# Moving a neighbour softmax into the feed-forward phase of the image before

**Profiler page.** One profiled execution on the slowest core, in us unless ns is written; L12 is line 12 of the kernel. 1 busy time (PEld: TensorE's weight loads), 2 busy tenths in 40 slices (PEclk: granted clock), 3 DMA queues, 4 the chain that ended last, 5 costly groups with the idle time before them and its releaser, 6 DMA issues. The chain is left out here.

```text
span 2402.4 us, 33360 instructions
## 1 busy us (share of the span) xinstructions
PE 2050.9 (85%) x12138; PEld 1194.6 (50%) x12138; DVE 1641.1 (68%) x2763; ACT 1342.0 (56%) x2665; POOL 168.0 (7%) x213
## 2 busy tenths in 40 slices
PE   0799979899789998989868998788978999878897
PEld 0322256588432235669723224467964322545795
DVE  3778864756678886377568898556765789746566
ACT  0678732544578853265457875244645787424464
POOL 1000010300100001020010000021010000102001
PEclk9999979988789997989888999898876799889887
DMA  5300000001130000000131000000004000000010
GB/s 172 85 1 1 1 1 1 1 1 27 32 81 1 1 1 1 1 1 1 27 80 33 1 1 1 1 1 1 27 14 99 1 1 1 1 1 1 1 27 27
DMA packets 15350, 45.40 MB, mean 19 GB/s; under 512 B 5222, under 2 KB 6887, under 8 KB 14536
## 3 DMA queue, kind: packets, MB, share of 16 engines
q1 hardware_dynamic: 15180, 43.17, 6.9%
HBM read 22.98 MB, written 6.29 MB: 12 GB/s over the span
## 5 line engine op out<-in xcount | busy, mean ns | idle before, releaser
L659 ACT ACTIVATE arena<-ps 128x1024 f32<-128x1024 f32 x384 | 386.5, 1025 | 58.4 <-PE ps L569 55.3
L585 PE MATMUL ps<-arena 128*32 128x512 f32 x1536 | 371.2, 605 | 0.0
L585 PE MATMUL ps<-arena,ones 128*32 128x512 f32 x1536 | 371.1, 605 | 0.0
L344 DVE SCALAR_TENSOR_TENSOR arena<-arena,lepew 128x1024 f32<-128x1024 f32 x288 | 357.8, 1279 | 2.6
L640 ACT ACTIVATE arena<-ps 128x512 f16<-128x512 f32 x512 | 281.9, 601 | 102.1 <-PE ps L559 95.2
L559 PE MATMUL ps<-arena,query_stack 96*128 96x512 f16 x768 | 250.4, 418 | 44.6 <-DVE partial_max L702 34.3
L702 DVE TENSOR_REDUCE partial_max<-ps 128x1 f32<-128x512 f32 x256 | 176.6, 690 | 108.5 <-PE ps L559 105.7
L569 PE MATMUL ps<-query_stack,arena 97*128 97x512 f16 x768 | 204.9, 390 | 4.8 <-ACT query_stack L644 4.8
L559 PEld LDWEIGHTS ps<-arena,query_stack 96*128 96x128 f16 x768 | 64.7, 103 | 257.7 <-DVE partial_max L702 96.7
L585 PEld LDWEIGHTS ps<-arena 128*32 128x32 f32 x1536 | 73.3, 110 | 195.9 <-issue 187.4
L1260 PEld LDWEIGHTS ps<-centering,x_image 96*128 96x128 f32 x768 | 121.5, 235 | 55.3 <-DVE arena L1425 35.2
(11 more groups left out here) (214 smaller groups left out, 3832.8 us busy)
## 6 DMA issues: line engine op xcount, KB each, us to landing
arena<-arena SPq DMA_DIRECT2D x72, 128.0 KB, 2.3
arena<-in_x SPq DMA_DIRECT2D x20, 384.0 KB, 6.3
x_image<-in_x SPq DMA_DIRECT2D x4, 1536.0 KB, 9.4
out<-x_image SPq DMA_DIRECT2D x16, 384.0 KB, 3.0
dft_second<-in_tf SPq DMA_DIRECT2D x1, 3168.0 KB, 16.9
query_stack<-arena SPq DMA_DIRECT2D x36, 64.0 KB, 2.0
idft_first<-in_ui SPq DMA_DIRECT2D x1, 2112.0 KB, 15.5
arena<-arena SPq DMA_DIRECT2D x12, 170.0 KB, 3.1
```

The source lines that it names most:

```text
L344: return dve.scalar_tensor_tensor(out=dst, in0=src, scalar=w, in1=dst, op0=ALU.mult, op1=ALU.add)
L585: ins = pe.matmul(acc(c, g), w, m.e[:, (2 * r + g % 2) % 4, c * CH:(c + 1) * CH], start=rr == 0, stop=rr == PER_HEAD - 1)
L659: act.activation(m.e[:, T % 4, :], slot(T), ACT.Exp).then_inc(s["exped"], 1)
```

**Starting point.**

| what | value |
| --- | --- |
| time, median of 3 | 2399.65 us (2397.34 to 2421.55) |
| profiled execution, its own time | 2404.19 us |
| its span | 2402.4 us |
| TensorE busy | 2050.9 us, 85% |
| VectorE busy | 1641.1 us, 68% |
| ScalarE busy | 1342.0 us, 56% |
| GpSimd busy | 168.0 us, 7% |
| mean granted TensorE clock | 0.893 of full |
| `dft_second` load, once | 3168 KB, 16.9 us from issue to landing |

**Reference program.**

```python
x_samp = x.reshape(B, C, hh, R, ww, R).mean(axis=(3, 5))
x_unfold = x.reshape(B, C, hh, R, ww, R).transpose(0, 2, 4, 3, 5, 1).reshape(B, nn_, R * R, C)
...
distribution = jnp.einsum('bhdn,bhnm->bhdm', v, attn).reshape(B, C, hh, ww)
samp_unfold = unfold3(x_samp)
dmat = jnp.einsum('bnpc,bckn->bnpk', x_unfold, samp_unfold) * dist_scale
dmat = jax.nn.softmax(dmat, axis=-1)
feat_unfold = unfold3(distribution)
feature = jnp.einsum('bnpk,bckn->bnpc', dmat, feat_unfold)
out = feature.reshape(B, hh, ww, R, R, C).transpose(0, 5, 1, 3, 2, 4).reshape(B, C, H, W)
out = out + lepe
out = jnp.einsum('oc,bchw->bohw', proj_w, out) + proj_b[None, :, None, None]
```

**Patch.** The pooled image, its logits and the softmax of the next image are computed one image ahead. Pooling moves into the spectral block, the softmax into the last feed-forward block, as the stages `near_*` beside the eight steps; for the first image both run in the setup. The turned probabilities rest in `m.near`, 102 rows of the 4096 words of the second DFT table `m.tf`, which is therefore loaded anew in each convolution block. The mask is added by a matrix product in bfloat16 instead of by VectorE, and all logits use one PSUM bank. To free PSUM banks, the feed-forward block has one bank for its transposes in place of two and two banks for the up products in place of three, which leave PSUM in three copies in place of one. The distribution block keeps the windows and the output products, with four output banks.

```diff
+        m.near = m.tf.rearrange("p k r -> p (k r)")[0:WIN, 0:N]
+def near_logits(pe, m, p_near, g):
+    if g >= 1:
+        pe.wait_ge(s["exped"], 4 * g)
+    pe.matmul(four_rows(near_bank(m)), m.ident16, m.mask16.rearrange("p (a w) -> p a w", a=1).broadcast_to([128, 4, WIN]),
+              start=True, stop=False)
+    for r in range(4):
+        q = 4 * g + r
+        ins = pe.matmul(near_bank(m)[:, r * WIN:(r + 1) * WIN], m.xn[0:C, q * 128:(q + 1) * 128],
+                        m.samp[:, q * SPW:q * SPW + WIN], start=False, stop=r == 3)
+    ins.then_inc(s["logits"], 1)
+def near_shift(dve, m, p_near, g):
+    dve.wait_ge(s["logits"], g + 1)
+    dve.tensor_reduce(m.rowv[:, w:w + 4], four_rows(near_bank(m)), AX.X, ALU.max, negate=True).then_inc(s["lowest"], 1)
+    dve.wait_ge(s["lowest"], g + 1)
+    dve.tensor_scalar(m.rowv[:, w:w + 4], m.rowv[:, w:w + 4], C ** -0.5, None, ALU.mult).then_inc(s["shifted"], 1)
+def near_exp(act, m, p_near, g):
+    act.wait_ge(s["shifted"], g + 1)
+    if g >= 3:
+        act.wait_ge(s["turned"], g - 2)
+    for r in range(4):
        ...
+        act.activation(m.probs[g % 3][:, w], near_bank(m)[:, w], ACT.Exp, scale=C ** -0.5,
+                       bias=m.rowv[:, c:c + 1], accum_out=m.rowv[:, c2:c2 + 1]).then_inc(s["exped"], 1)
+def near_invert(dve, m, p_near, g):
    ...
+    dve.reciprocal(m.rowv[:, w:w + 4], m.rowv[:, w:w + 4]).then_inc(s["inverted"], 1)
+def near_scale(pool, m, p_near, g):
    ...
+    pool.tensor_tensor(p, p, m.rowv[:, w:w + 4].rearrange("p (a w) -> p a w", w=1).broadcast_to([128, 4, WIN]),
+                       ALU.mult).then_inc(s["probs"], 1)
+def near_turn(pe, m, p_near, g):
    ...
+        ins = pe.transpose(near_turned(m)[:, r * 128:(r + 1) * 128], m.probs[g % 3][:, r * WIN:(r + 1) * WIN], m.ident)
+    ins.then_inc(s["turned"], 1)
+def near_keep(act, m, p_near, g):
+    act.wait_ge(s["turned"], g + 1)
+    act.activation(m.near[:, g * CH:(g + 1) * CH], near_turned(m), ACT.Copy).then_inc(s["kept"], 1)
@@ setup_phase: for the first image, one after the other on each engine
+            for i in range(NEAR + 1):
+                if i < NEAR:
+                    near_exp(act, m, p_near, i)
+                if i >= 1:
+                    near_keep(act, m, p_near, i - 1)
@@ norm_ffn_phase, ScalarE, step i of the last block
                         root(n - 1)
                         square(n)
                         lay(n - 3)
+                    if near(i - 1):
+                        near_exp(act, m, p_near, i - 1)
+                    if near(i - 3):
+                        near_keep(act, m, p_near, i - 3)
                     if kind == "ffn":
                         leave_down(i - DOWN)
                         leave_up(i - UP)
@@ norm_ffn_phase, TensorE, step i
+                    if near(i - 3):
+                        near_turn(pe, m, p_near, i - 3)
                     if kind == "ffn":
                         down(i - DOWN)
                         up(i - UP)
+                    if near(i):
+                        near_logits(pe, m, p_near, i)
@@ norm_ffn_phase, leave_up
-                act.activation(up16[g % 2], up_banks, ACT.Copy).then_inc(s["up"], 1)
+                for t in range(HT):
+                    q = HT * g + t
+                    act.wait_ge(s["up_mm"], q + 1)
                    ...
+                    act.activation(up16[g % 2][:, t * CH:(t + 1) * CH], up_bank(q), ACT.Copy).then_inc(s["up"], 1)
@@ conv_phase
+        @block.sync
+        def _(sp):
+            sp.dma_start(m.tf, second_table).then_inc(p_table.by_name["loaded"], 16)
@@ spectral_phase, TensorE and VectorE
+            pe.wait_ge(p_table.by_name["loaded"], 16)
             turn(0)
...
+                if b in (4, 6):
+                    pool_half(dve, m, p_next, b // 2 - 2)
@@ distribute_phase, TensorE after the change
+            sums(0)
+            sums(1)
+            filtered(0)
+            filtered(1)
+            window(0)
+            for g in range(G):
+                if g + 1 < G:
+                    window(g + 1)
+                spread(g)
+                if g + 2 < G:
+                    filtered(g + 2)
```

More of the change, by code:

```diff
@@ L51 @@
 FILTER_LATER = 6
+NEAR = LOW // 4
 ARENA = 25104
@@ L123, in setup_phase @@
     parts = m.biasr.rearrange("p f (i c) -> p f i c", i=2)
-    loads += [(bnr, d["bn2r"]), (ones_raw, d["biasl"]), (bias, d["ribias"])]
+    od += 2 * H2
+    negmask = m.arena[:, od:od + WIN]
+    loads += [(bnr, d["bn2r"]), (ones_raw, d["biasl"]), (bias, d["ribias"]), (negmask, d["negmask"])]
     with nc.Block() as block:
@@ L146, in _ @@
             pool.sem_inc(s["eps"], 1)
+            for g in range(NEAR):
+                near_scale(pool, m, p_near, g)
         @block.vector
@@ L170, in _ @@
             link(dve.tensor_copy(m.biasl, ones_raw))
+            link(dve.tensor_copy(m.ident16, m.ident))
+            link(dve.tensor_copy(m.mask16, negmask))
+            dve.sem_inc(s["mask"], 1)
             for band in range(3):
@@ L199, in _ @@
                 norm_ahead(dve, m, p_next, j)
-            dve.wait_ge(p_next.by_name["normed"], NCH)
+            for i in range(2):
+                pool_half(dve, m, p_next, i)
+            for g in range(NEAR):
+                near_shift(dve, m, p_near, g)
+                near_invert(dve, m, p_near, g)
         @block.scalar
@@ L214, in setup_phase @@
     p_next.clear()
+    p_near.clear()
 def chunk_statistics(dve, m, image, j):
@@ L281, in norm_ahead, with pool_half @@
                       ALU.mult).then_inc(p_next.by_name["normed"], 1)
+def pool_half(dve, m, p_next, i):
+    s = p_next.by_name
+    dve.wait_ge(s["normed"], NCH * (i + 1) // 2)
+    v = m.xn[0:C, i * N // 2:(i + 1) * N // 2].rearrange("p (a two) -> p a two", two=2)
+    t = m.pair_sums[:, i * N // 4:(i + 1) * N // 4]
+    dve.tensor_tensor(t, v[:, :, 0], v[:, :, 1], ALU.add).then_inc(s["half_pooled"], 1)
+    dve.wait_ge(s["half_pooled"], 2 * i + 1)
+    t2 = t.rearrange("p (a two b) -> p a two b", two=2, b=LOW)
+    u = m.quad_sums[:, i * NQ // 2:(i + 1) * NQ // 2].rearrange("p (a b) -> p a b", b=LOW)
+    dve.tensor_tensor(u, t2[:, :, 0, :], t2[:, :, 1, :], ALU.add).then_inc(s["half_pooled"], 1)
+    dve.wait_ge(s["half_pooled"], 2 * i + 2)
+    rows = slice(1 + i * LOW // 2, 1 + (i + 1) * LOW // 2)
+    dve.tensor_scalar(m.samp.rearrange("p (a b) -> p a b", b=SPW)[:, rows, 1:1 + LOW], u, 0.25, None, ALU.mult)\
+       .then_inc(s["pooled"], 1)
@@ new lines, in near_bank, with near_turned, four_rows @@
+def near_bank(m):
+    return m.ps[:, 6 * CH:6 * CH + 4 * WIN]
+def near_turned(m):
+    return m.ps[0:WIN, 3 * CH:4 * CH]
+def four_rows(ap):
+    return ap.rearrange("p (r w) -> p r w", r=4)
+def near_logits(pe, m, p_near, g):
+    s = p_near.by_name
+    if g >= 1:
[7 more added lines that the diff above has]
+    ins.then_inc(s["logits"], 1)
@@ new lines, in near_turn @@
+def near_turn(pe, m, p_near, g):
+    s = p_near.by_name
+    pe.wait_ge(s["probs"], g + 1)
+    if g >= 1:
+        pe.wait_ge(s["kept"], g)
+    for r in range(4):
+        ins = pe.transpose(near_turned(m)[:, r * 128:(r + 1) * 128], m.probs[g % 3][:, r * WIN:(r + 1) * WIN], m.ident)
+    ins.then_inc(s["turned"], 1)
+def near_keep(act, m, p_near, g):
+    s = p_near.by_name
+    act.wait_ge(s["turned"], g + 1)
+    act.activation(m.near[:, g * CH:(g + 1) * CH], near_turned(m), ACT.Copy).then_inc(s["kept"], 1)
@@ L420, in attention_phase @@
     ks, vs = ([(kind, j) for j in range(NCH)] for kind in "kv")
-    groups = ks + vs[:4] + [("q", j) for j in range(NQ // CH)] + vs[4:] + [("t", j) for j in range(NT // 4)]
+    groups = ks + [("q", j) for j in range(NQ // CH)] + vs + [("t", j) for j in range(NT // 4)]
     kq = [g for g, (kind, _) in enumerate(groups) if kind in "kq"]
-    banks = [g if g < 12 else g - 8 if g < 14 else (g - 14) % 4 for g in range(len(groups))]
-    banks[8:12] = range(4)
+    banks = [g if g < NCH else g % 4 for g in range(len(groups))]
     samp = m.samp[:, :].rearrange("p (a b) -> p a b", b=SPW)
@@ L436, in released @@
             eng.wait_ge(s["high"], g + 1)
[L438 to L447, removed]
     def project(pe, g):
@@ L739, in close_sums @@
                 dve.tensor_copy(m.avs[h][:, 0:CH], m.ps[:, 4 * CH:5 * CH]).then_inc(s["summed0"], 1)
-            for i, g in enumerate(kq):
+            for g in kq:
                 rest(dve, g)
-                if i in (1, 3):
-                    pool_half(dve, link, i // 2, s["pooled"])
             for M in range(EARLY // NCH):
@@ L792, in distribute_phase, with out_bank @@
     s = ph.by_name
-    G = LOW // 4
+    G = NEAR
     dist = m.dist.rearrange("p (a b) -> p a b", b=SPW)
[L795 to L798, removed]
     windows = [m.vt_flat[0:WIN, 2 * CH + i * 4 * C:2 * CH + (i + 1) * 4 * C] for i in range(4)]
+    OUT = (0, 1, 6, 7)
     def bank(b, p=128, w=CH):
         return m.ps[0:p, b * CH:b * CH + w]
[L804 to L808, removed]
+    def out_bank(g):
```

(131 more changed lines are left out.)

78 lines of the change are left out of this document (37 added, 41 removed).

**After the run.** New time over old: 1.0785, so slower.

The changed kernel takes 2596.97 us (median of 4, 2583.31 to 2609.34) against 2405.65 us of the kernel before in the same comparison: a ratio of the means of 1.0785, 95% interval 1.069 to 1.0881. It is slower by about 8%, more than twice as much as forecast. The profiled executions have spans of 2581.6 and 2402.4 us, a difference of 179.2 us.

What follows compares the result with a forecast made beforehand. Neither changed stage was taken as filled by one engine; ScalarE's work was to lengthen the last feed-forward stage. Per image 28 - 14 - 4 = +10, four times +40, plus 36 in setup: 2400 + 76, about 2475 us, range 2415 to 2530.

Steps and rivals of the forecast that it cites:

- The direction: Whole kernel: slower by over 1%, chance 0.80; within 1% 0.10, faster by over 1% 0.10.
- number of table loads: Last feed-forward stage: 15 loads per image where attention now has one, 14 x 1.283 = 18 us.
- last feed-forward block: Added exponentials, copies and table loads make this stage 28 us longer per image.
- distribution block: Without logits and softmax transposes the stage falls from 44 to an estimated 30 us, saving 14 us per image.
- start of attention: Pooling leaves the start of attention, saving about 4 us per image.
- softmax of the first image in the setup: Setup, nothing left to hide it: eight serial rounds at about 4.5 us each, +36 us.
- pooling in the spectral block: Pooling moves from the start of attention to the spectral phase; no cost was given for it there.
- a sum of ScalarE's work: Last feed-forward stage: about 63 us of ScalarE work in 53 us with idle head and tail, so 28 us longer.
- case for a faster kernel: Loads fall in ScalarE's waits, feed-forward grows only 8 us, distribution shrinks to 25: about 2384 us; faster by over 1%: 0.10.

**Why the prediction was wrong.**

The direction and the number of table loads were right, the size was not: +76 us were forecast, +179 us are between the two traces. Term by term, four images (us):

| step | forecast | measured |
| --- | --- | --- |
| last feed-forward block | +112 | +153.6 |
| distribution block | -56 | -14.3 |
| start of attention | -16 | -19.0 (attention block) |
| softmax of the first image in the setup | +36 | +42.5 |
| pooling in the spectral block | 0 | +25.2 |
| other blocks | 0 | -8.8 |

**Main cause.** The kernel is slower because the softmax stretches the last feed-forward block from 42 to 81 us per image (77.5 in the first). With the softmax left out of that block alone the block took 38.8 us (42.3 in the fourth image), and the kernel 2408.6 us in one run, beside 2404.5 us (2359.3 to 2422.1) of the kernel before and 2597 us with it.

Two things were shown to make it dear. One is the function table of ScalarE: exponentials and square roots alternate, 15 loads of 1.283 us per image; with a plain scaled copy in place of the exponentials the four blocks together lost 62.3 of 351.5 us. That is not the time of the loads alone: in the step that was read, which fell from 9.14 to 6.19 us, 1.99 of the 2.95 us came from matrix products that ran at a granted clock of 1.00 in place of 0.50; what lifted the clock stays open.

The other is that the eight steps became a ring through ScalarE and TensorE: exponentials, copy of the first up product, third up product, logits, centring, and the squares of the next step, 9.14 us a round. Without any load the ring still took 6.19 us a round at full clock, with TensorE waiting for ScalarE's copy and ScalarE for TensorE's centring. A third bank for the up products, beside a control that like it leaves out the transposes of the probabilities and their copy, took 18.0 us off the four blocks at the same clock and with the loads in place.

These two do not make up the whole: with the scaled copy and the third bank together the block is still 21 us longer than without the softmax. TensorE is busy 16 us more in it, and it waits 6.1 us for the one bank of the logits; what part each has was not tried.

**The step that failed first: a sum of ScalarE's work.** The prediction added up ScalarE's work in the last feed-forward block, about 63 us, put its waits inside the block at nothing beyond an idle head and tail, and made the block 28 us longer. The work was counted well, 61.39 us were measured. But a sum of work bounds a stage only from below: TensorE was busy 58.75 of the 81 us too, neither was full, and they took turns. Inside the block ScalarE stood seven times for TensorE's centring, 12.8 us in the second image. The term came out at 38.4 us per image, 10.4 more than forecast. The 53 us from which the prediction started were a window that took in 10.7 us around the block of 42.3 us; that 53 and 28 make the 81 us measured from first to last TensorE work is therefore chance.

**The step that failed worst in proportion: 14 us less in the distribution block.** 3.6 us were measured (14.3 / 4). The prediction took the logits and transposes off the stage, estimated 30 us for the rest, and did not ask what the faster TensorE would then meet. It met the last six filter pieces on VectorE: in three of four images it did half of the block in 13.6 us at full clock, stood 8.1 us, and did the other half in about 28.7 us at a granted clock of 0.51. With those pieces left out the block took 36 us in place of 50.4, still more than 30. Two other things stand beside this. The 44 us from which the 14 were taken were a window inside a block that lasted 54.0 us in that image and 50.7 to 50.8 in the others, so even the estimate of 30 us would have meant 21 to 24 us. And the 3.6 us are in part the luck of one execution: over six traces with the same program for this block it took about 40 us in 14 of 24 images, which is 10 us less than before, and about 50 in the rest.

**The table loads were foreseen rightly,** 15 in each image, because the trace before already showed one load in each direction per image. The Trainium skill, page "ScalarE: Activation LUTs", section "Table sets: the hidden batching unit", gives the rule behind it: batch activations by table set and not by function. The trace agrees, with 60 loads in the loop where the kernel before had 8, 4 of which (the group norm's) remain beside the 60. The same page, section "What ACT_TABLE_LOAD costs", puts a switch at 2.66 us, a load of 1283 ns and a drain of 1380 ns. An estimate from that page's figure, 60 switches at 2.66 us, is 160 us, which is close to the 153.6 us measured and would make a tempting story. The traces decide against it: the load is 1283 ns and starts within 0.02 us of the end of the work before it, the first exponential starts 1.30 us after the start of the load, and taking all the loads out of the block returned 62.3 us.

**Smaller terms.** The prediction moved the pooling into the spectral block without a price. The second half of it runs on VectorE behind the last norm, in front of the last sum of that block, and TensorE's pause before the feed-forward block grew from 1.8 to 5.4 us in each image, 14 us in all. The other 11 us go with TensorE's clock and not with the pooling: the same 748 TensorE instructions took 103.4 us at a mean granted clock of 0.97 in one image of either trace, 109.4 to 113.2 us at 0.91 to 0.88 in the other three before, and 114.5 to 114.6 at 0.87 in the other three after. Between 9 and 10 us of the attention block's gain are one block of before that took 244.0 us, beside 233.6 to 235.5 of the others; the other three gained 2.2 to 2.5 us each, where 4 were forecast. The setup was sized nearly right: eight rounds of 4.5 us, and the pooling of the first image, which the 36 us did not hold. The prediction's case for a faster kernel was added up wrongly: a block longer by 8 us, less 19 and 4 us elsewhere, four times, and 36 us more make -24 and not -16 us, so 2376 and not 2384 us; the forecast itself does not rest on it.

**What to carry to other kernels.**

Before work is moved into a stage with idle engines, write down the order of each engine's program in one step and close the ring: what must be done on the other engine before this one's next step can start, counting shared banks as well as data. Idle shares of two engines that wait for each other are no room. Keep functions of two table sets out of one loop, as the exponentials and square roots here, with 15 loads in each image; and when work is taken off the busiest engine, look up which wait that engine will arrive at earlier, and whether it will stay at full clock there.

**What was not expected of the hardware.**

TensorE's clock made the same distribution block last 40.3 or 50.4 us in one execution: after the same wait of 8.1 us its second half ran at a mean granted clock of 0.81 (18.4 us) in the first image and 0.51 (28.6 to 28.7 us) in the second and third. With the filter pieces that it waits for left out the clock still fell, from 1.00 to 0.52, behind a stretch of 7.70 us in which TensorE was busy 7.69; what brings it down there stays open. Work taken off TensorE can thus return little: here logits and transposes that had kept it busy for 16.8 us left the block of each image, and in 10 of 24 images the block was less than 4 us shorter than before.
